# Second attention in sixteen slots per step: a Trainium2 hybrid transformer kernel

### Which function is being tuned?

```python
Q = (x @ wq.T + bq).reshape(b, l, h, hd).transpose(0, 2, 1, 3)   # h = 16 heads, hd = 16
K, V = ...                                                        # the same with wk, bk and wv, bv
scores = jnp.einsum('bhqd,bhkd->bhqk', Q, K) / scale
scores = jnp.where(causal[None, None], -1e9, scores)
...                                                               # head_gates (b, h) from a small MLP on x.mean(axis=1)
scores = scores * head_gates[:, :, None, None]
attn = jax.nn.softmax(scores, axis=-1)
out = jnp.einsum('bhqk,bhkd->bhqd', attn, V)
return out.transpose(0, 2, 1, 3).reshape(b, l, d) @ wo.T + bo
```

### What does the change do?

A step is now 16 slots, one for a head. Each slot holds the scores and the transposed scores of its head, and pieces of what was the first phase are spread over the slots: transposes and projections of the sequence that comes in, suffix sums, output projection. The pieces go through two PSUM banks of their own (`p_f`), and a table (`PIECES`, `Desk`) gives the order in which they take these banks. The value products of a group of four heads are issued in one piece in the first slot of the next group, into a bank of their own, and the exponentials go into a ring of six heads. The matmuls that added the causal mask to the scores are gone; VectorE adds a mask from SBUF while it reduces, with `tensor_tensor_reduce`, which also writes a bfloat16 result that nothing reads. ScalarE now evacuates the projections. The maxima of the step are transposed and moved in two halves. On the queue of SyncE, the loads of the first half of the heads stand behind the move of the first half of the maxima. The core of the diff:

```diff
+RING = 6
+VBUF = 3
+SH = HEADS // 2
+
+PIECES = {0: ("Q0",), 2: ("Q1", "M1"), 3: ("Q2", "B3"), 4: ("Q3",), 6: ("V0", "C0"), 7: ("V1", "C1"), 8: ("B0", "E0"),
+          10: ("E1", "O0"), 11: ("O1", "B1"), 12: ("M0", "E2"), 13: ("A0",), 14: ("E3", "A1"), 15: ("B2",)}
+BEHIND = {"A0": -1, "A1": -1, "Q0": 0, "Q1": 0, "Q2": 0, "Q3": 0, "V0": 0, "V1": 0, "E0": 1, "E1": 1, "E2": 1, "E3": 1,
+          "M0": 1, "M1": 2, "B0": 2, "B1": 2, "B2": 2, "B3": 3, "C0": 3, "C1": 3, "O0": 3, "O1": 3}
...
+class Desk:
+
+
+
+    def __init__(self):
+        self.at, self.taken, counts = {}, {}, {"act": 0, "dve": 0}
+        self.order = []
+        for k in range(-1, BATCH + 3):
+            for h in range(HEADS):
+                for piece in PIECES.get(h, ()):
+                    b = k - BEHIND[piece]
+                    if 0 <= b < BATCH:
+                        who = "dve" if piece[0] in "BO" else "act"
+                        counts[who] += 1
+                        self.at[piece, b] = len(self.order)
+                        self.taken[piece, b] = counts[who]
+                        self.order.append((who, counts[who]))
+
+    def bank(self, piece, b):
+        return self.at[piece, b] % 2
+
+    def before(self, piece, b):
+        n = self.at[piece, b]
+        return self.order[n - 2] if n >= 2 else None
...
-        mask_s = sb("mask_s", [P, P], BF16)
+        mask_s = sb("mask_s", [P, SEQ])
         mask_t = sb("mask_t", [P, P], BF16)
+        junk = sb("junk", [P, 2, WIDTH], BF16)
...
-        p_s = ps("p_s", [P, 3, 512])
+        p_s = ps("p_s", [P, 2, 512])
         p_t = ps("p_t", [P, 3, 512])
-        p_p = ps("p_p", [P, 2, 512])
+        p_v = ps("p_v", [P, 512])
+        p_f = ps("p_f", [P, 2, 512])
...
+            def maxima_in(b, g):
+                sp.wait_ge(f_act, desk.taken[f"M{g}", b])
+                for i in range(3):
+                    sp.dma_start(qs[KR + i:KR + i + 1, b % 2, g * SH:(g + 1) * SH, :].rearrange("a h (i n) -> a (h i) n", n=P),
+                                 mT[i * SH * BT:(i + 1) * SH * BT, :]).then_inc(m_in[g], 16)
+
+            def parts_to(b):
+                sp.wait_ge(q_parts, b + 1)
+                sp.dma_start(w_view[b % 2], qp[:, :, :, :].rearrange("p i j n -> p (i j) n")).then_inc(parts_out, 16)
+
+            def stack(b, g):
+                sp.wait_ge(parts_out, 16 * b + 16)
+                wait(sp, t_ps, 2 * (HEADS * (b - 2) + SH * (g + 1)))
+                for q, to, order in ((0, qs, SPLIT_Q), (1, ks, SPLIT_K)):
+                    for r, part in enumerate(order):
+                        sp.dma_start(to[r * HD:(r + 1) * HD, b % 2, g * SH:(g + 1) * SH, :],
+                                     r_view[b % 2, part, q, :, g * SH:(g + 1) * SH, :]).then_inc(stacked[b % 2][g], 16)
...
+            for k in STEPS:
+                if live(k - 1):
+                    stack(k - 1, 1)
+                if live(k + 1) and k >= 0:
+                    tokens_in(k + 1)
+                if live(k - 3):
+                    residual_in(k - 3)
+                if live(k - 2):
+                    maxima_in(k - 2, 1)
+                if live(k):
+                    parts_to(k)
+                if live(k - 3):
+                    tokens_out(k - 3)
+                if live(k - 1):
+                    maxima_in(k - 1, 0)
+                if live(k):
+                    stack(k, 0)
...
+            for k in STEPS:
+                if live(k - 2):
+                    group(k - 2, 0)
+                    weigh(k - 2)
+                    group(k - 2, 1)
+                if live(k):
+                    split(k, 0)
+                if live(k - 2):
+                    group(k - 2, 2)
+                if live(k):
+                    split(k, 1)
+                    split(k, 2)
+                if live(k - 2):
+                    group(k - 2, 3)
+                if live(k):
+                    behind(k)
...
+            def exponentials(b, h, m):
+                t = HEADS * b + h
+                act.wait_ge(t_ps, 2 * t + m + 1)
+                if m == 0 and t >= RING:
+                    act.wait_ge(pv_ps, (t - RING) // GH + 1)
+                lo, hi = (0, 512) if m == 0 else (512, WIDTH)
+                nc.scalar.activation(pt[:, t % RING, lo:hi], p_t[:, :, :].rearrange("p a n -> p (a n)")[:, lo:hi], ACT.Exp).then_inc(exp_ev, 1)
...
+            for k in STEPS:
+                for h in range(HEADS):
+                    if live(k - 2):
+                        exponentials(k - 2, h, 0)
+                    if h == 1 and live(k):
+                        projected(k, 0)
+                        high(k, 0)
+                    if h == 2 and live(k - 2):
...
+                    if h == 13 and live(k - 1):
+                        maxima(k - 1, 0)
+                    if h == 13 and live(k - 1):
+                        suffix(k - 1, 2)
+                    if h == 14 and live(k + 1):
+                        turned(k + 1, 0)
+                    if h == 15 and live(k - 1):
+                        suffix(k - 1, 3)
+                    if h == 15 and live(k + 1):
+                        turned(k + 1, 1)
+                    if live(k - 2):
+                        exponentials(k - 2, h, 1)
 
         @block.vector
...
+            spot = {3: 0, 2: 512, 0: 896, 1: 1024}
+
+            def reduce_block(b, h, i, src):
+                n = (i + 1) * P
+                return V.tensor_tensor_reduce(junk[:, h % 2, spot[i]:spot[i] + n], src, mask_s[:, SEQ - n:], -1.0, -MASKED, ALU.add, ALU.min, mneg[:, b % 2, h, i:i + 1])
+
+            def maxima(b, h, m):
+                u = 3 * (HEADS * b + h) + m
+                if m == 0:
+                    wait(dve, smax, u - 3)
+                    if h == 0 and b >= 2:
+                        dve.wait_ge(w_ready, b - 1)
+                        dve.wait_ge(m_ok, 2 * (b - 2) + 2)
+                dve.wait_ge(s_ps, u + 1)
+                src = p_s[:, u % 2, :]
+                if m == 0:
+                    reduce_block(b, h, 3, src).then_inc(smax, 1)
+                elif m == 1:
+                    reduce_block(b, h, 2, src[:, 0:3 * P])
+                    reduce_block(b, h, 0, src[:, 3 * P:4 * P]).then_inc(smax, 1)
+                else:
+                    reduce_block(b, h, 1, src[:, 0:2 * P]).then_inc(smax, 1)
...
+            for k in STEPS:
+                for h in range(HEADS):
+                    if live(k - 1):
+                        maxima(k - 1, h, 0)
+                        maxima(k - 1, h, 1)
+                    if h == 0 and live(k - 2):
+                        max_parts(k - 2, 1)
+                    if h == 0 and live(k - 3):
+                        back(k - 3, 2)
+                    if h == 1 and live(k - 2):
+                        rest(k - 2)
...
+                    if h == 14 and live(k - 2):
+                        sums_out(HG * (k - 2) + 2)
+                    if live(k - 1):
+                        maxima(k - 1, h, 2)
...
+            def place(piece, b):
+                last = desk.before(piece, b)
+                if last:
+                    pe.wait_ge(evacuated[last[0]], last[1])
...
+            def scores(b, h, m):
+                u = 3 * (HEADS * b + h) + m
+                if m == 0 and h % SH == 0:
+                    pe.wait_ge(stacked[b % 2][h // SH], 192 * (b // 2) + 192)
+                wait(pe, smax, u - 1)
+                for i, lo in (((3, 0),), ((2, 0), (0, 384)), ((1, 0),))[m]:
+                    last = mm(p_s[:, u % 2, lo:lo + (i + 1) * P], qs[0:KR, b % 2, h, i * P:(i + 1) * P], ks[0:KR, b % 2, h, 0:(i + 1) * P],
+                              start=True, stop=True, skip_group_check=True)
+                last.then_inc(s_ps, 1)
...
+            def sums(G, blocks):
+                if 0 in blocks:
+                    pe.wait_ge(vg_ok, G + 1)
+                    wait(pe, ot_ok, G)
+                    pe.wait_ge(exp_ev, 2 * GH * (G + 1))
+                for i in blocks:
                     for g in range(GH):
-                        if t:
-                            weights(k, par, GH * j + g)
-                        if s:
-                            scores(k, par, GH * j + g)
-                    if t:
-                        sums(k, par, j)
-
-            def scores(k, par, h):
-
-                n = 3 * (HEADS * (k - 1) + h)
-                query = lambda i: qs[0:KR, 1 - par, bass.ds(h, 1), i * P:(i + 1) * P].rearrange("p a n -> p (a n)")
-                keys = lambda i: ks[0:KR, 1 - par, bass.ds(h, 1), 0:(i + 1) * P].rearrange("p a n -> p (a n)")
-                for m, blocks in enumerate((((3, 0),), ((2, 0), (0, 384)), ((1, 0),))):
-                    pe.wait_ge(smax, n + m + 1)
-                    for i, lo in blocks:
-                        hi = lo + (i + 1) * P
-                        mm(p_s[:, m, lo:hi], query(i), keys(i), start=True, stop=False, skip_group_check=True)
```

(219 more changed lines are left out.)

444 lines of the change are left out of this document (153 added, 291 removed).

### What did one profiled run look like?

The page is one execution under the profiler, slowest core; times in us unless marked ns, Lnnn a source line. Parts: engine busy times, 40 slices in busy tenths (PEclk is TensorE's granted clock), DMA queues, the critical chain, the costliest instruction groups (busy, mean ns, idle before and its releaser), DMA issues. The chain is left out here.

```text
span 3196.4 us, 38289 instructions
## 1 busy us (share of the span) xinstructions
PE 2526.8 (79%) x14108; PEld 1708.2 (53%) x14125; DVE 1744.6 (55%) x3288; ACT 882.3 (28%) x1566; POOL 972.5 (30%) x542
## 2 busy tenths in 40 slices
PE   1856665543558999985699999999998866999998
PEld 1544443332555666662356666666665555566666
DVE  6499999997452222217356665665665435222221
ACT  0232222220351011101034444444443445101110
POOL 0156666664161111110323234233232016111111
PEclk6987788876759999997689999999999965999999
DMA  3000000000662233314755665566566054223331
GB/s 143 1 0 27 27 26 33 33 28 25 242 232 96 92 108 115 118 53 135 121 90 109 99 102 101 110 102 103 107 100 101 28 200 175 94 94 105 110 115 47
DMA packets 221389, 299.48 MB, mean 94 GB/s; under 512 B 20573, under 2 KB 195709, under 8 KB 218186
## 3 DMA queue, kind: packets, MB, share of 16 engines
q1 hardware_dynamic: 202122, 253.54, 32.2%
q0 software_dynamic: 12448, 32.64, 2.8%
q10 hardware_dynamic: 6688, 11.54, 1.0%
HBM read 197.09 MB, written 101.07 MB: 93 GB/s over the span
## 5 line engine op out<-in xcount | busy, mean ns | idle before, releaser
L1561 DVE TENSOR_REDUCE b_mneg<-b_p_s 128x1 f32<-128x512 f32 (+3 forms) x1024 | 416.8, 484 | 36.1 <-PE b_p_s L1735 36.1
L1433 ACT ACTIVATE b_pt<-b_p_t 128x512 f32<-128x512 f32 (+1 forms) x512 | 340.2, 703 | 290.4 <-PE b_p_t L1747 290.2
L1734 PE MATMUL b_p_s<-b_ks,b_qs 96*128 96x512 bf16 (+3 forms) x1024 | 242.5, 312 | 21.5 <-DMA b_ks<-parts 19.9
L1746 PE MATMUL b_p_t<-b_qs,b_ks 99*128 99x512 bf16 (+3 forms) x1024 | 233.3, 302 | 21.7 <-DVE b_xr L1523 13.9
L542 PE MATMUL a_p_c<-a_ident,a_grp 128*128 128x128 f32 x512 | 81.1, 314 | 214.2 <-DVE a_grp L440 214.2
L1079 PE MATMUL n_p_y<-n_w,n_hT 128*128 128x256 f32 x1024 | 225.0, 380 | 1.6 <-issue 1.0
L1079 PE MATMUL m_p_y<-m_w,m_hT 128*128 128x256 f32 x1024 | 225.0, 380 | 1.5 <-issue 0.8
L1070 PE MATMUL n_p_h<-n_xeT,n_w 128*128 128x512 f32 x512 | 224.3, 596 | 0.9 <-DVE n_xeT L964 0.9
L1070 PE MATMUL m_p_h<-m_xeT,m_w 128*128 128x512 f32 x512 | 224.0, 596 | 0.9 <-DVE m_xeT L964 0.9
L1079 PEld LDWEIGHTS n_p_y<-n_w,n_hT 128*128 128x128 f32 x1024 | 193.2, 190 | 30.9 <-issue 5.3
L1079 PEld LDWEIGHTS m_p_y<-m_w,m_hT 128*128 128x128 f32 x1024 | 193.2, 190 | 30.9 <-issue 5.3
(11 more groups left out here) (414 smaller groups left out, 4884.4 us busy)
## 6 DMA issues: line engine op xcount, KB each, us to landing
m_w<-in_L_ffn_w SPq DMA_DIRECT2D x32, 1024.0 KB, 8.6
n_w<-in_L_ffn_w SPq DMA_DIRECT2D x32, 1024.0 KB, 8.4
parts<-b_qp SPq DMA_DIRECT2D x16, 1536.0 KB, 6.1
b_qs<-parts SPq DMA_DIRECT2D x192, 128.0 KB, 4.6
b_ks<-parts SPq DMA_DIRECT2D x192, 128.0 KB, 7.4
rows<-m_ye ACTq DMA_DIRECT2D x16, 520.0 KB, 16.1
m_xe<-rows SPq DMA_DIRECT2D x16, 520.0 KB, 3.5
n_xe<-rows SPq DMA_DIRECT2D x16, 520.0 KB, 3.5
```

The source lines that it names most:

```text
L1433: nc.scalar.activation(pt[:, g, lo:hi], p_t[:, :, :].rearrange("p a n -> p (a n)")[:, lo:hi], ACT.Exp).then_inc(exp_ev, 1)
L1561: red = lambda i, src: V.tensor_reduce(to(i), src, AX.X, ALU.max, negate=True)
L1734: mm(p_s[:, m, lo:hi], query(i), keys(i), start=True, stop=False, skip_group_check=True)
L1746: mm(p_t[:, bank, lo:lo + SEQ - j * P], key(j), queries(j), start=True, stop=False, skip_group_check=True)
```

### How fast was the old version?

| | |
|---|---|
| median of 3 runs | 3199.12 us (3198.36 to 3200.26) |
| the profiled execution: its time, its span | 3198.28 us, 3196.4 us |
| TensorE matmul busy | 2526.8 us (79%) |
| VectorE busy | 1744.6 us (55%) |
| ScalarE busy | 882.3 us (28%) |
| GpSimd busy | 972.5 us (30%) |
| first projections to last output projection of `stage_b` | 1515 to 2590 us of the span |

### Did it help?

The edit cost 5.7% of the run time.

The changed kernel takes 3380.74 us (median of four runs, 3378.22 to 3383.68), the kernel before beside it 3198.74 us. The ratio is 1.0569 with a 95% interval of 1.0551 to 1.0587: the change costs 182 us.

A forecast was written before the change was run, and what follows sets the result against it. TensorE was taken to bound the step nearly throughout; 56 us of slots plus 8 us of stall made 64 us, 2.7 more, over 14 steps 38 us, less some 15 us at the ends: 3220 us, between 3140 and 3290.

The forecast's parts named there:

- The prediction's sum for a step: Steady step of the second attention: 56 us of work plus about 8 us of waiting, 64 us, 2.7 more than before.
- The slots: The sixteen per-head pieces of a step: the larger of TensorE's and VectorE's time in each sums to about 56 us.
- TensorE's own work: TensorE in a merged step: without the idle 4 us and the mask matmuls it alone would need about 53 us.
- The matmuls that add the causal mask: Scores on TensorE: removing them saves an estimated four times 0.06 us a head, or 4 us a step.
- the unevenness of the slots: Within a step: pieces with value products and a projection take TensorE about 5 us; light ones wait for VectorE.
- the case without any stall: If the loads cause no wait: a step of 56 us saves about 75 us and the kernel ends at 3125 us.
- The stall: Before the next step's first score matmul: moves and loads need 13.6 us, so TensorE stops for about 8 us.
- The cover: End of a step: the rest of slot 13 and slots 14 and 15 hide some 5.5 us of the loads.
- The clock: TensorE before the change: busy 54.9 of 59 us at the full granted clock; no loss of clock was forecast.
- The ends: First and last steps of the kernel: they become shorter and give back some 15 us.

### Why was the prediction right in direction and wrong in size?

The forecast was slower, 3220 us in a range of 3140 to 3290 us; the kernel takes 3380.74 us, 182 us more than before. The main cause was foreseen: in the changed kernel TensorE stands about 10.4 us at the head of each step, because the loads of the next eight heads are issued late, behind the store of the output and the move of the maxima, in the slot of head 13 (a step is now sixteen slots, one for each head, 0 to 15). When the loads alone were issued earlier, right after their data was written, the kernel took 3193.41 us, 187 us less, and a step 61.8 instead of 74.7 us (61.3 before the change). That is the whole of the measured loss.

The prediction's sum for a step was 56 us of slots and 8 us of stall, together 64; measured were 74.7. Two terms that were too small and one that was left out make up the 10.7 us.

**The slots: 56 us predicted, 61.8 measured.** This is the largest miss: with slots of 56 us the same stall and the same clock would have cost 7.7 us a step instead of 13.4. It has two parts. TensorE's own work was to be 53 us and was 56.0, against 57.4 before. The matmuls that add the causal mask were to save 4 us of it by going; put back on TensorE in the kernel with early loads they kept it busy 3.0 us longer and cost the step 2.0 us (3213.23 against 3193.41 us for the kernel). And TensorE was to be idle only through the unevenness of the slots, 3 us a step; with early loads it is idle 5.8 us, more than the 4 us of the kernel before. The waits behind it are many small ones, up to 0.9 us each: 2.4 us a step for the maxima, 1.0 us for the exponentials, 2.3 us for evacuations of the two shared banks. A part of the wait for the maxima comes from VectorE standing behind GpSimd; with the maxima taken apart into bfloat16 parts two slots later the step took 0.8 us less (3178.91 us). For the case without any stall the prediction had named 3125 us (its own terms, the shorter ends with them, give 3110); that case took 3193.41 us. The merging took idle time out of the first phase and put it back at the borders of the slots. TensorE had been busy 93.5% of the step, so beyond the mask matmuls there was little to win from the start.

**The stall: 8 us predicted, 10.4 measured.** The cover was right: in the step around 2060 us of the trace the move of the maxima went out at 2052.1 us and TensorE's last matmul before the stall ended at 2057.9 us, 5.8 us where 5.5 was said. Moves and loads take longer than I had it, 15.7 us in that step where 13.6 was said. I took the time in which the DMA engines were busy, 12.5 us, for the time from issue to landing; the same loads had already needed 13.3 us in the kernel before. In the changed kernel 13.8 us pass in that step from the first load's issue to the first matmul (13.0 to 14.9 us until the last landing over all steps), and the three small moves before them take 1.9 us of the queue, not 1.1. That the second twelve loads were issued right behind explains some 0.4 to 0.5 us: held back until the first score matmul of the step, they left the wait at 10.1 us where the same count gives 10.5 us with them, and the kernel at 3372.82 us.

**The clock: not in the sum, 2.6 us.** After the wait the granted clock of slot 0 was 0.62, most of it at 1.2 GHz (in the step around 2060 us from 2060.5 to 2074.1 us), and this first slot behind the wait, which TensorE fills, takes 8.2 us instead of 5.6. With matmuls in the wait whose result nobody reads, slot 0 took 5.64 us at a grant of 1.00, the step 2.0 us less and the kernel 3349.37 us, though it did 10.5 us more work a step. The step gained 2.0 and not 2.6 us because these matmuls and the wait left behind them are 0.5 us longer than the wait was. The Trainium skill, "TensorE: Matmul & The Clock Gate", Part 1, says that the clock is gated by how busy the array has lately been, and that the throttled level is half of the full one; these runs agree, with 4.16 us against 2.36 us for the same 32 matmuls in a slot that ran partly at each level. The prediction spoke of the full clock before the change and never asked whether it would survive a stall of 8 us. So the failed step is the sum for a step: slots of 56 us that were 61.8, a stall of 8 that was 10.4, and a clock put at nothing that cost 2.6.

**The ends: 15 us predicted, about 12 measured.** Up to the first full step the kernel is 7.9 us longer, behind the last one 19.6 us shorter.

The reduction that also adds the mask, for which there was no row to go by, costs what the plain one did: the four of a head fill 1.7 us against 1.6 us, and the reads of the accumulator behind them (83 ns) lie mostly under the next reduction.

### What carries over to other kernels?

When phases are merged, go through the queue that feeds them as carefully as through the engines: a load that used to be hidden by a phase is now hidden only by what is left of the step after its issue, and it goes out behind everything that stands before it on its queue, whether it depends on it or not. Price a load by the time from issue to the first use, not by the busy time of the DMA engines, and add to a long stall of TensorE the slow matmuls behind it (2.6 us behind 10.4 us here). And take the busy share of the limiting engine first: at 93.5% the most that a perfect merge can give is the rest, and each new handoff eats from it.

### What did the runs show of the hardware?

- VectorE's conversion of 32 float32 columns to bfloat16, SBUF to SBUF, took 3.19 us instead of 0.18 us when it started 0.9 us after a GpSimd subtraction of 2048 columns, and ended with it (2033.42 against 2033.38 us). With the mask matmuls back it started 1.2 us after one, took 2.90 us and again ended with it (1840.98 against 1840.94 us). The reductions from PSUM, whose second operand lies in SBUF, kept their time inside such subtractions: 28 of 384 columns took 550 to 555 ns and 29 of 128 columns 285 to 290 ns, as elsewhere (550 to 559, 283 to 290). The Trainium skill, "SBUF — State Buffer", "SBUF: two separate sides", has a port pair that VectorE and GpSimd share, held by one of them for a whole instruction; moved to a slot in which GpSimd was idle the conversion took 0.18 us, which agrees.
- Twelve loads of 128 KB take about 14 us from the first issue to the last landing (13.0 to 14.9 us over the 16 sequences with twelve more right behind them, 13.1 to 14.1 us with those held back, 12.8 to 14.7 us in the kernel before). What is issued later on the queue delayed what was issued before by some 0.5 us at most (on average 14.1 against 13.6 us). The second twelve, issued right behind, landed 18.2 to 21.4 us after their own first issue, against 12.5 to 14.4 us when held back.
- A stall of TensorE of 9.8 us (2057.9 to 2067.7 us) cost another 2.6 us afterwards, since the grant was at one half until 2074.1 us. Filling such stalls with useless matmuls took 31 us off the kernel (3349.37 against 3380.74 us).
